# Macaron layer on one core: the score products of the last attention turn over five PSUM banks in place of two

### What is the reference?

```python
def ffn(hs):                                  # 16 heads, 8 numbers a head
    Q, K, V = heads(hs @ q_w + q_b), heads(hs @ k_w + k_b), heads(hs @ v_w + v_b)
    attn = softmax(einsum('bhsk,bhtk->bhst', Q[..., :8], K) / sqrt(8))
    ao = einsum('bhst,bhtv->bhsv', attn, V)
    mla_out = concat(ao, 0) @ o_w + o_b
    probs = softmax(mla_out @ router_w + router_b)       # 8 experts, the best 2 of them
    return hs + 0.3 * sum over the 2 experts of weight * (gelu(mla_out @ w1 + b1) @ w2 + b2)

x = x + 0.5 * ffn(layernorm(x))
x = x + linear_attention(layernorm(x))        # 8 heads of 64, segments of 64 tokens
x = x + 0.5 * ffn(layernorm(x))
```

### Which lines change?

In the last turn (a = END - 1) the scores of the exponentials use five banks, 0, 1, 5, 6 and 7 in this order: block i goes to bank number i modulo 5 of these. `score_bank` says where a block's score lies, for PE and for ACT; `score_bank_free` says how many exponentials must be done before a score may be written. Before block 2, the first in one of the three banks of the maxima, PE waits once until all maxima are taken.

```diff
         SCE, SIDE, PVB, SCM = bank[0:2], bank[2:4], bank[4], bank[5:8]
+        WIDE = SCE + SCM
+
+        def score_bank(a, i):
+
+            return WIDE[i % len(WIDE)] if a == END - 1 else SCE[i % 2]
+
+        def score_bank_free(a, i):
+
+            if a < END - 1:
+                return a * SC + i - 1
+            if i < len(SCE):
+                return a * SC
+            return a * SC + i + 1 - len(WIDE) if i >= len(WIDE) else 0
...
-                            act.activation(PT[:, i % 8, :], SCE[i % 2][:, :], ACT.Exp).then_inc(probs_ready, 1)
+                            act.activation(PT[:, i % 8, :], score_bank(e, i)[:, :], ACT.Exp).then_inc(probs_ready, 1)
...
-                wait(pe, probs_ready, a * SC + i - 1)
-                pe.matmul(SCE[i % 2][:, :], KS[par][0:K_EXP, h, t * P:(t + 1) * P], QS[par][0:K_EXP, h, :],
+                if a == END - 1 and i == len(SCE):
+                    pe.wait_ge(scm_drained, END * SC)
+                wait(pe, probs_ready, score_bank_free(a, i))
+                pe.matmul(score_bank(a, i)[:, :], KS[par][0:K_EXP, h, t * P:(t + 1) * P], QS[par][0:K_EXP, h, :],
                           start=True, stop=True).then_inc(sce_filled, 1)
```

### What does the profiler show before the change?

How to read it: one execution, slowest core, us unless ns; L and a number is a source line. 1 busy time by engine, 2 the same in 40 slices (tenths; PEclk the granted TensorE clock), 3 DMA queues, 4 the chain that set the end, 5 groups by cost and what they waited for, 6 DMA issues and landing times. The chain is left out here.

```text
span 2245.7 us, 40893 instructions
## 1 busy us (share of the span) xinstructions
PE 1848.4 (82%) x12392; PEld 1021.6 (45%) x12393; DVE 1484.8 (66%) x3529; ACT 936.7 (42%) x1694; POOL 553.3 (25%) x640
## 2 busy tenths in 40 slices
PE   1799999999759994999999954899999998499930
PEld 1433333332249982676666641223333332299920
DVE  2678888888244444888887743878888884344423
ACT  0156666666612222444444310266666667122200
POOL 2222232331122214111110002213323311322256
PEclk9889999999979996999999975799999999699965
DMA  8325333321022223111110024354333220122245
GB/s 195 64 54 131 66 59 67 70 54 22 13 72 74 71 69 129 29 39 39 39 39 12 19 52 86 63 119 91 64 61 69 56 34 12 57 74 70 73 138 183
DMA packets 154622, 153.21 MB, mean 68 GB/s; under 512 B 20364, under 2 KB 145036, under 8 KB 154124
## 3 DMA queue, kind: packets, MB, share of 16 engines
q1 hardware_dynamic: 113600, 98.95, 19.5%
q10 hardware_dynamic: 30636, 27.21, 4.5%
q0 software_dynamic: 10240, 25.18, 4.0%
HBM read 86.60 MB, written 58.20 MB: 64 GB/s over the span
## 5 line engine op out<-in xcount | busy, mean ns | idle before, releaser
L588 DVE TENSOR_REDUCE f_M<-bank 128x1 f32<-128x512 f32 x1024 | 674.6, 686 | 193.4 <-PE bank L858 183.5
L498 ACT ACTIVATE f_PT<-bank 128x512 f32<-128x512 f32 x1024 | 572.9, 596 | 295.5 <-PE bank L875 290.7
L858 PE MATMUL bank<-f_KS,f_QS 96*128 96x512 bf16 x1024 | 404.1, 401 | 75.8 <-DVE f_M L588 39.9
L875 PE MATMUL bank<-f_QS,f_KS 99*128 99x512 bf16 x1024 | 394.0, 389 | 44.4 <-ACT f_PT L498 31.5
L875 PEld LDWEIGHTS bank<-f_QS,f_KS 99*128 99x128 bf16 x1024 | 99.7, 99 | 421.9 <-ACT f_PT L498 304.8
L885 PE MATMUL bank<-f_PT,f_V 128*32 128x512 f32 x2048 | 273.0, 607 | 0.0
L858 PEld LDWEIGHTS bank<-f_KS,f_QS 96*128 96x128 bf16 x1024 | 100.9, 99 | 206.1 <-DVE f_M L588 138.5
L1119 PE MATMUL bank<-f_room,f2m_gT 128*128 x568 | 136.0, 383 | 0.3 <-ACT f2m_gT L1055 0.3
L1119 PE MATMUL bank<-f_room,f1m_gT 128*128 x568 | 136.0, 383 | 0.1
L427 POOL DMA_INDIRECT routed_rows<-f_AO,f_rows_i x128 | 124.6, 973 | 42.1 <-issue 42.1
L1055 ACT ACTIVATE f1m_gT<-f1m_hb 128x512 f32<-128x512 f32 x71 | 44.7, 630 | 155.2 <-DVE f1m_hb L1076 155.2
(11 more groups left out here) (254 smaller groups left out, 2922.8 us busy)
## 6 DMA issues: line engine op xcount, KB each, us to landing
f_QS<-q_parts SPq DMA_DIRECT2D x192, 64.0 KB
f_KS<-k_parts SPq DMA_DIRECT2D x168, 64.0 KB
expert_rows<-f1m_y ACTq DMA_DIRECT2D x71, 128.0 KB, 1.8
expert_rows<-f2m_y ACTq DMA_DIRECT2D x71, 128.0 KB, 1.7
xr<-f_xr SPq DMA_DIRECT2D x16, 512.0 KB, 3.1
f_room<-in_L_ffn_w SPq DMA_DIRECT2D x2, 4096.0 KB, 21.6
q_parts<-f_q SPq DMA_DIRECT2D x16, 384.0 KB, 2.5
k_parts<-f_k SPq DMA_DIRECT2D x16, 384.0 KB, 2.5
```

The costliest lines, as they stand in the source:

```text
L498: act.activation(PT[:, i % 8, :], SCE[i % 2][:, :], ACT.Exp).then_inc(probs_ready, 1)
L588: dve.tensor_reduce(M[:, t, h:h + 1], SCM[(a * SC + i) % 3][:, :], AX.X, ALU.max).then_inc(scm_drained, 1)
L858: pe.matmul(SCM[(a * SC + i) % 3][:, :], QS[par][0:K_MAX, h, t * P:(t + 1) * P], KS[par][0:K_MAX, h, :], start=True, stop=True).then_inc(s ...
L875: pe.matmul(SCE[i % 2][:, :], KS[par][0:K_EXP, h, t * P:(t + 1) * P], QS[par][0:K_EXP, h, :], start=True, stop=True).then_inc(sce_filled, 1)
```

### What were the times without the change?

| | |
|---|---|
| median of 3 runs | 2254.07 us (2248.26 to 2256.01) |
| the profiled execution | 2247.4 us, span 2245.7 us |
| mean granted clock of PE over the span | 0.919 of 2.4 GHz |
| PE busy | 1848.4 us (82%) |
| DVE busy | 1484.8 us (66%) |
| ACT busy | 936.7 us (42%) |
| POOL busy | 553.3 us (25%) |

### What was predicted before the run?

In the last turns ACT and PE wait for each other, two banks making scores late behind each weighing block. Intervals save 12.1 us a pass, 24.2 in two: 2254.1 - 24.2 = 2229.9 us, range 2220 to 2240.

### Faster or slower?

Faster: a run takes 1.2% less time than it did.

| | before | changed |
|---|---|---|
| median, first measurement | 2254.5 us (4 runs) | 2226.9 us (4 runs, 2222.6 to 2228.7) |
| ratio | | 0.988, interval [0.9856, 0.9904] |
| median, second measurement | 2254.9 us (11 runs) | 2225.5 us (5 runs, 2222.5 to 2229.8) |
| ratio | | 0.988, interval [0.9861, 0.9899] |
| profiled execution, span | 2247.4, 2245.7 us | 2228.7, 2227.0 us |

A ratio is the time of the changed kernel divided by that of the kernel before; the brackets behind it hold its 95% interval. The kernel became faster by 1.2%, 27 us by the ratio (22 to 32 us by the interval of the first measurement). The forecast was 2229.9 us in a range of 2220 to 2240.

What follows compares the result with a forecast made beforehand.

Steps and rivals of the forecast that it cites:

- The sum of a pass: Last turn of each pass, added by intervals between ACT's group starts: 12.1 us saved, 47.04 us down to about 35.
- 4 to 5, PE waits for aoT: Last turn, group 4 to 5: PE waits for ACT's copy aoT before its second score; 2.34 us, saving 0.55.
- 8 to 9, PVB's copy: Last turn, group 8 to 9: router products on PE, router exponential and PVB copy on ACT; 2.8 us, saving 0.55.
- 9 to 15: Last turn, groups 9 to 15: six periods of 1.99 us plus 0.2 for small prefix products, saving 5.2 us.
- 15 to the last copy: Last turn, group 15 to the copy of PVB: last exponentials, then their weighing alone; 3.33 us, saving 0.20.
- they start 0.49 us apart: ACT's own pace in the last turn: exponentials start 0.49 us apart, so four take 1.97 us.
- PE binds by a hair in plain groups: Last turn, groups without copies: PE's period of 1.99 us sets the pace over ACT's 1.97, down from 2.88.
- It moves along as a whole: Chain behind the last copy, through POOL's last scatter to the next stage: shifts earlier unchanged, costed at nothing.
- the stricter waits of scores 0 to 2: Last turn's start: scores 0 and 1 wait for one exponential more, score 2 for all maxima; costed at nothing.
- The weighing is not late: Answers a rival: the fourth weighing waits for its exponential, period 2.48 us, 6.7 us saved a pass, 2240.7 us; chance 0.08.
- The stage's end did hang on the turn: Answers a rival: the stage's end hangs on some transfer starting at a fixed time, no gain, 2254 us; chance 0.03.
- The clock did not fall inside the turn: Answers a rival: PE's clock drops to the lower level for the whole last turn, period 3.98 us, 2289 us; chance 0.03.

Runs made afterwards that it cites:

- the half scores: Against the changed kernel, each last-turn score covers 256 of its 512 columns and the exponential reads these twice; turns of 33.68 us, 0.68 less.

### Why was the prediction right, point by point?

**The bound** was read rightly: ACT ran dry behind each weighing block for want of banks. Three and four banks show it, with the periods the same sum gives.

**The sum of a pass** was 12.1 us and measured 12.68. By its intervals, forecast and measured:

| groups | forecast | measured |
|---|---|---|
| 0 to 2 | 3.95 | 3.82 |
| 2 to 3 | 1.99 | 1.91 |
| 3 to 4, aoT | 2.47 | 2.43 |
| 4 to 5, PE waits for aoT | 2.34 | 2.50 |
| 5 to 8 | 5.97 | 5.90 |
| 8 to 9, PVB's copy | 2.8 | 2.85 |
| 9 to 15 | 12.14 | 11.57 |
| 15 to the last copy | 3.33 | 3.39 |

(The 3.95 is 8 x 0.49, which makes 3.92; the slip is 0.03 us.) The largest miss, 0.57 of the 0.62 us by which the two columns differ, is the term of groups 9 to 15, "6 x 1.99 = 11.94, and 0.2 for the small prefix products". It lets PE bind in each group. But while ACT was held up by the copy of PVB, PE had gone ahead of it over the free banks, so ACT then ran four groups at its own 1.91 us. From PE's first score of a group to its exponential it is 0.77 us in group 9 (584.93 to 585.70) and 0.43 in group 13 (592.91 to 593.34), when the lead is used up; the last two intervals take 1.96 and 1.97. The prefix products fell into this lead and cost nothing; with four banks their group, 12 to 13, takes 2.08 us.

The pace itself was mis-sized too: "they start 0.49 us apart". Where ACT waits for nothing its exponentials start 0.478 us apart (4 in 1.91), and that bounds groups 0 to 3 and 9 to 13. The pair in the earlier trace rows shows 0.49, but there a wait of ACT had just ended. The estimate from the Trainium skill, page "Perfetto Trace Analysis", section on Scalar/DVE operations, was 0.48 and agrees with the start times. What the prediction drew from it, that PE would then bind in those groups also, did not come out: the first 16 exponentials ran in one row without a wait. "PE binds by a hair in plain groups" holds from group 5 to 8 and from 13 on (1.97); where scores lay ready, ACT bound.

Against this stands the wait for aoT, 0.16 us longer than forecast. I let the copy end 0.60 us after its start, as its row said before; at the end of a row of exponentials its record lasts 0.79, and so PE waited longer.

**"It moves along as a whole"** was wrong by 0.9 us a pass, in the good direction: the stretch behind the turn became shorter, through the later fall of PE's clock, which the sum had put at nothing. With it the sum of what was measured is 2 x (12.68 + 0.9) = 27.2 us, against 27 by the ratio and 27.6 and 29.4 by the medians. That it comes within 0.2 us is luck in part, since the interval of the ratio is 22 to 32 us; the 12.68 us of the turn do not depend on it, as they repeat within 0.02 us in every profile of the two kernels. The forecast of 24.2 us was short by 1.2 us in the turns and by 1.8 behind them.

**Costed at nothing**, rightly: the stricter waits of scores 0 to 2. PE issues five scores in one row right behind the previous turn's block, as the earlier trace rows had let one expect:

```profile
565.59 1.25 PE L890 MATMUL bank<-f_QS,f_KS 99*128 99x512 bf16 x5
566.67 0.39 PE L821 MATMUL bank<-ident,f_PVS 128*128 128x128 f32 x2
```

**The rivals.** The weighing is not late: blocks last 1.06 us. In the half scores, where PE outruns ACT, they show what that rival looks like (1.32 us), and even there ACT loses nothing, as it is the bound itself. The stage's end did hang on the turn: the next stage followed the last copy by 30.5 to 31.4 us. The clock did not fall inside the turn: 1.00 in both windows, with PE idle 0.36 of 33 us. The rule of the Trainium skill's page "TensorE: Matmul & The Clock Gate", section "A second HAM failure mode: psum-queue depth-cycling", that a clock can swing between its levels where products cycle through banks, does not show here: with two, three, four and five banks the granted clock is 1.00 in every last turn.

### What carries over to other kernels?

Where an in-order engine alternates short products that feed another engine with a block that does not, ask which product of a group has to wait for a result of its own group, because that wait delays the block too and comes anew in each group. It is not enough that the ready results carry the consumer through the block: with three banks three scores are ready, 1.43 us of ACT's work against a block of 0.99, and a group still takes 2.40 us. One buffer for each product of a group, four here, took that wait away, and one more gave 0.25 us. In the last turn of a staggered loop the buffers of the stage that has run out are free for the others. Once the wait is gone, compare the two engines' own paces before buying more: here they were 1.91 and 1.97 us, and halving one engine's work gave a fifth or less of what halving both gave.

### What I had not expected of the hardware

In a long row of exponentials the starts are 0.478 us apart but the records grow, from 592 ns for the first to 778 for the sixteenth; whole trace 589/597/813 against at most 603 ns in the same turn before:

```profile
L511 ACT ACTIVATE f_PT<-bank x16: 592/684/778, 566.3 to 573.5; 128x512 f32<-128x512 f32 x16
...
L511 ACT ACTIVATE f_PT<-bank x1024: 589/597/813, 134.1 to 1897.3; 128x512 f32<-128x512 f32 x171
```

Over fifteen starts that is 12.4 ns more each, so the ends are 0.490 apart. It is the ends that free banks: in this turn the semaphore that PE waits for (`probs_ready`) rises 8 to 10 ns after the end of each record, short or long. After a wait of ACT the records are short again (598 ns in group 4); with half scores, where ACT hardly waits, they reach 1121 ns. Why they grow is open. The page's mean of 606 ns for one exponential, up from 596, is no slower ACT: its starts are as close as ever seen here.
